# The stretch between the recurrence and the experts of a fused decoder layer: expert choice in two parts, counts in fp16, slot products on ScalarE

**Trace summary.** One profiled execution on the slowest core, in us unless ns is written; L12 is line 12 of the kernel. 1 busy time (PEld: TensorE's weight loads), 2 busy tenths in 40 slices (PEclk: granted clock), 3 DMA queues, 4 the chain that ended last, 5 costly groups with the idle time before them and its releaser, 6 DMA issues.

```text
span 502.0 us, 13436 instructions
## 1 busy us (share of the span) xinstructions
PE 403.6 (80%) x4678; PEld 308.6 (61%) x4678; DVE 382.4 (76%) x1575; ACT 235.6 (47%) x803; POOL 139.0 (28%) x207
## 2 busy tenths in 40 slices
PE   7979899899999999999999766118999999998000
PEld 4535666687877878778787655116677767776000
DVE  5676878988879788797887636785789888894184
ACT  1553166433333332333333124334998888962053
POOL 0031332211213121121211220154134554413284
PEclk9988999999999999999999778557999999999655
DMA  8950129010111102011020000006544565101482
GB/s 286 358 177 1 33 68 300 21 46 1 43 41 31 52 0 73 10 31 52 0 76 1 24 1 24 22 27 215 171 134 147 191 214 198 48 7 48 136 290 104
DMA packets 38238, 46.49 MB, mean 93 GB/s; under 512 B 4283, under 2 KB 32702, under 8 KB 38202
## 3 DMA queue, kind: packets, MB, share of 16 engines
q1 hardware_dynamic: 34474, 35.93, 21.9%
q0 software_dynamic: 3200, 9.40, 5.9%
q10 hardware_dynamic: 528, 0.69, 0.5%
HBM read 35.04 MB, written 11.01 MB: 92 GB/s over the span
## 4 chain that ended last, share of the span: by engine, by line
PE 39%; DVE 29%; issue 12%; ACT 11%; POOL 4%; DMA 3%; ACTq 0%; SPq 0%; DVEq 0%; POOLq 0%
PE bank L758 38%; DVE h L1142 3%; DVE mb L1133 3%; DVE ub L1131 3%; ACT arena L676 2%; ACT arena L667 2%; ACT arena L705 2%; DVE h L1145 2%; DVE hist L1143 2%; DVE st L1205 1%; ACT kp L676 1%; DVE vp L1480 1%; DVE tm L1174 1%; DVE mb L1134 1%; DVE arena L1535 1%
## 5 line engine op out<-in xcount | busy, mean ns | idle before, releaser
L549 ACT ACTIVATE rzb<-bank 128x32 f32<-128x32 f32 x128 | 25.4, 199 | 103.0 <-PE bank L758 101.7
L758 PE MATMUL bank<-h,whp 128*128 128x32 f16 x1143 | 62.1, 184 | 5.2 <-DVE h L1142 2.6
L1131 DVE TENSOR_TENSOR_SCAN ub<-rzb,bank 128x32 f32<-128x32 f32 x128 | 28.0, 218 | 38.8 <-ACT rzb L549 37.7
L758 PE MATMUL bank<-arena 128*128 128x320 f16 x384 | 56.2, 304 | 1.4 <-DVE arena L1527 1.4
L758 PE MATMUL bank<-arena,kp 128*128 128x320 f16 x384 | 54.5, 299 | 0.0
L758 PEld LDWEIGHTS bank<-h,whp 128*128 128x128 f16 x1143 | 41.7, 96 | 15.5 <-DVE h L1145 3.5
L552 ACT ACTIVATE nb<-ub 128x16 f32<-128x16 f32 x128 | 27.9, 218 | 48.1 <-DVE ub L1131 48.1
L758 PEld LDWEIGHTS bank<-arena 128*128 128x128 f16 x384 | 37.7, 100 | 16.4 <-DVE arena L1527 1.6
L758 PEld LDWEIGHTS bank<-hsb,at_w 66*64 66x64 f32 x256 | 24.9, 135 | 34.6 <-DVE hsb L1137 23.0
L758 PEld LDWEIGHTS bank<-arena,kp 128*128 128x128 f16 x384 | 37.4, 98 | 14.1
L758 PE MATMUL bank<-hsb,at_w 66*64 66x16 f32 x256 | 36.5, 218 | 7.3 <-DVE hsb L1137 7.1
(11 more groups left out here) (209 smaller groups left out, 935.9 us busy)
## 6 DMA issues: line engine op xcount, KB each, us to landing
wbuf<-in_w SPq DMA_DIRECT2D x16, 1024.0 KB
ybuf<-zero POOLq DMA_DIRECT2D x8, 512.0 KB, 7.4
wbuf<-ybuf SPq DMA_DIRECT2D x16, 256.0 KB, 5.5
xin_t<-in_xT SPq DMA_DIRECT2D x16, 128.0 KB, 2.3
arena<-in_ctxT SPq DMA_DIRECT2D x4, 512.0 KB, 7.0
xfin_t<-in_xT SPq DMA_DIRECT2D x16, 128.0 KB, 2.2
xres<-in_xtok SPq DMA_DIRECT2D x16, 128.0 KB, 2.1
x_d<-x SPq DMA_DIRECT2D x8, 256.0 KB, 2.3
```

The source lines that it names most:

```text
L549: nc.scalar.activation(od(rzb[:]), RZ[j][:, s * 2 * B:(s + 1) * 2 * B], ACT.Sigmoid).then_inc(q["r_ready"], 1)
L758: return nc.tensor.matmul(out_, lhsT, rhs, start=start, stop=stop, skip_group_check=True)
L1131: nc.vector.tensor_tensor_scan(ub[:], rzb[:, 0:2 * B], NS[j][:, s * 32:s * 32 + 32], 0.0, ALU.mult, ALU.add).then_inc(q["npre_ready"], 1)
```

**Timings so far.**

| | us |
|---|---|
| three runs | 501.08, 504.72, 508.35 |
| median | 504.72 |
| the profiled execution | 503.91 |
| its span, first to last instruction | 502.0 |
| mean granted TensorE clock | 0.908 of full speed |

**Reference program.**

```python
S = 2048; C = int(1.25 * S / 8)                      # 320
logits = xf @ gate_w + gate_b
probs = softmax(logits, axis=1)
topk_p, topk_i = top_k(probs, 2)
topk_pn = topk_p / sum(topk_p)                       # weights of the two choices
mask = one_hot of topk_i                             # S x 8
rank = cumsum(mask, axis=0)                          # place in the expert's list
slot = where(mask & (rank <= C), rank - 1, C)        # over capacity: dropped
idx = buf[:, :C]                                     # the inverse: token of each slot
h = relu(einsum('ecd,edh->ech', x[idx], w1) + b1)    # 256 -> 1024
out = einsum('ech,ehd->ecd', h, w2) + b2             # 1024 -> 256
final.at[idx].add(out * weight)
```

**Patch.** Five edits, all between the recurrence and the experts, and one in where constants are stored.

1. `soften` no longer sums, inverts and multiplies: the choice and the weights are taken from the unnormalised exponentials. The MAX8 half of `choose` becomes `largest`, which also takes the wait for `ract`. For tiles 0 to 11, `largest` stands between `var_2(6)` and `logits(6, 0)`, and the index half behind `residual(7, 1)`.
2. `msk`, `cum`, `pre`, `suf` and the three selections are fp16, and so is `keep`. The selections move from `consts` (1,048 columns left) to `iota` (664 columns).
3. `hit` is computed by ScalarE, in 16 activations (both choices of one tile, 48 elements, scaled by the token number), ahead of `w_high(0, 0, .)`; GpSimd's two instructions go. TensorE waits for `hit_ready` before each of its first 16 products.
4. Each indirect DMA of a gather has its own semaphore (six in all); `rows_T` waits for the first before its first transpose, for the second before its third, and for the third before its fourth.
5. RT_EXP and RT_CUM follow the new count of steps (13 for 19).

```diff
-        iota16 = sb("iota16", [P, P + E * CT], F16)
+        iota16 = sb("iota16", [P, 4 * P + E * CT + E * TILES], F16)
+        lanes, steps = iota16[:, 0:P], iota16[:, 4 * P:4 * P + E * CT]
+        below, upto, under = (iota16[:, i * P:(i + 1) * P] for i in (1, 2, 3))
+        keep = iota16[:, 4 * P + E * CT:]
...
-        msk = sb("msk", [P, E, TILES])
-        cum = sb("cum", [P, E, TILES])
-        pre = sb("pre", [P, E, TILES])
-        suf = sb("suf", [P, E, TILES])
+        msk = sb("msk", [P, E, TILES], F16)
+        cum = sb("cum", [P, E, TILES], F16)
+        pre = sb("pre", [P, E, TILES], F16)
+        suf = sb("suf", [P, E, TILES], F16)
...
-            for j in range(2):
-                w = slice(j * TILES, (j + 1) * TILES)
-                pool.wait_ge(q["hi1_ready"], j + 1)
-                pool.tensor_tensor(hit[:, w, :], hi1[:, w, :], con("tok").unsqueeze(2).to_broadcast([P, TILES, E * CT]),
-                                   ALU.mult).then_inc(q["hit_ready"], 1)
...
-                        bounds_check=S - 1, oob_is_err=False).then_inc(q[f"xe{e % 2}"], 16)
+                        bounds_check=S - 1, oob_is_err=False).then_inc(q[f"xe{e % 2}{c}"], 16)
...
+            act.wait_ge(q["hi1_ready"], 2)
+            for k in range(TILES):
+                pair = [ap.rearrange("p (j k) c -> p j k c", j=2)[:, :, k, :] for ap in (hit, hi1)]
+                nc.scalar.activation(pair[0], pair[1], ACT.Copy, scale=con("tok")[:, k:k + 1]).then_inc(q["hit_ready"], 1)
 
             for p in range(4):
                 w_high(0, 0, p)
...
-            for i, name in enumerate(("le", "diag", "lt")):
-                last = mm(bank[0][:, 0:E * TILES], con(name), flat[i], i == 0, i == 2)
+            for i, sel in enumerate((below, upto, under)):
+                last = mm(bank[0][:, 0:E * TILES], sel, flat[i], i == 0, i == 2)
             last.then_inc(q["rmm"], 1)
...
-                if n % TILES == 0:
-                    pe.wait_ge(q["hit_ready"], n // TILES + 1)
+                if n < TILES:
+                    pe.wait_ge(q["hit_ready"], n + 1)
...
-                pe.wait_ge(q[f"xe{j}"], 16 * CT * (i + 1))
...
+                        if h <= c < 2:
+                            pe.wait_ge(q[f"xe{j}{c + h}"], 16 * (i + 1))
                         last = nc.tensor.transpose(bank[h][:, c * P:c * P + m], xe[j][0:m, c, h * P:(h + 1) * P], ident[0:m, 0:m])
...
+
+            def largest(a, b, part):
+
                 dve.wait_ge(q["ract"], part + 1)
-                then(nc.vector.tensor_reduce(mx[:, t], pe_[:, t, :], AX.X, ALU.add))
-                then(nc.vector.reciprocal(mx[:, t], mx[:, t]))
-                then(nc.vector.tensor_tensor(pe_[:, t, :], pe_[:, t, :], bk(mx[:, t]), ALU.mult))
-
-            def choose(a, b):
-
                 for k in range(a, b):
                     last = nc.vector.max(top[:, k, :], pe_[:, k, :])
                 then(last)
+
+            def choose(a, b):
+
                 for k in range(a, b):
                     last = nc.vector.max_index(topi[:, k, :], top[:, k, :], pe_[:, k, :])
                 then(last)
...
-            choose(0, TILES - 4)
             decay(c, NS[0])
             ret_low(c)
             stats_2(c - 1)
             var_2(c - 1)
+            largest(0, TILES - 4, 0)
             for j in range(2):
                 logits(c - 1, j)
                 norm_2(c - 1, j)
             residual(c, 0, (NS[1], RZ[1]))
             residual(c, 1, (NS[1], RZ[1]))
+            choose(0, TILES - 4)
             stats_2(c)
             var_2(c)
             logits(c, 0)
             logits(c, 1)
             soften(TILES - 4, TILES, 1)
+            largest(TILES - 4, TILES, 1)
             choose(TILES - 4, TILES)
...
-RT_EXP = (2, 9)
-RT_CUM = 19
+RT_EXP = (2, 6)
+RT_CUM = 13
```

More of the change, by code:

```diff
@@ L54 @@
 for _name, _w in (("ident", P), ("cosq", N), ("sinq", N), ("cosk", N), ("sink", N), ("mask", N),
-                  ("le", P), ("diag", P), ("lt", P), ("slot0", E * TILES), ("keep", E * TILES),
+                  ("slot0", E * TILES),
                   ("iota", E), ("tok", TILES), ("perm", P)):
@@ L270, in mk_decoder_kernel @@
                  "stat2 var2 eps2 rstd2 lg_ready x2_ready rt ract rmm "
-                 "zrow x2_st hi_ready hi1_ready hit_ready ws_ready ix_ready imm imm_read gix_ready xe0 xe1 w1l0 w1l1 w2l0 w2l1 xtr_ready xhi_ready xlo_ready h_mm h32_ready h_hi h_lo y_mm wsq_ready wnsum wnrm_ready winv_ready wscl_ready w_hi w_lo yT_ready ytr_ready yt_ready yst0 yst1 "
+                 "zrow x2_st hi_ready hi1_ready hit_ready ws_ready ix_ready imm imm_read gix_ready xe00 xe01 xe02 xe10 xe11 xe12 w1l0 w1l1 w2l0 w2l1 xtr_ready xhi_ready xlo_ready h_mm h32_ready h_hi h_lo y_mm wsq_ready wnsum wnrm_ready winv_ready wscl_ready w_hi w_lo yT_ready ytr_ready yt_ready yst0 yst1 "
                  "yl0 yl1 yl2 yl3 yl4 yl5 yl6 yl7 c_w c_even c_odd c_b stat3 var3 eps3 neg3 pow3 rstd3 o_ready ost0 ost1 ost2")
@@ L1447, in _ @@
             then(nc.vector.tensor_tensor(msk[:], oh[0][:], oh[1][:], ALU.add))
-            then(nc.vector.tensor_tensor_scan(cum[:].rearrange("p e k -> p (e k)"), con("keep"), msk[:].rearrange("p e k -> p (e k)"),
+            then(nc.vector.tensor_tensor_scan(cum[:].rearrange("p e k -> p (e k)"), keep, msk[:].rearrange("p e k -> p (e k)"),
                                               0.0, ALU.mult, ALU.add))
@@ L1476, in _ @@
                 nc.vector.tensor_tensor(hi1[:, w, :], hi[:, j, :].unsqueeze(2).to_broadcast([P, TILES, E * CT]),
-                                        iota16[:, P:].unsqueeze(1).to_broadcast([P, TILES, E * CT]), ALU.is_equal).then_inc(q["hi1_ready"], 1)
+                                        steps.unsqueeze(1).to_broadcast([P, TILES, E * CT]), ALU.is_equal).then_inc(q["hi1_ready"], 1)
             flat_lo = lo[:].rearrange("p j k -> p (j k)")
@@ L1480, in _ @@
                 nc.vector.tensor_tensor(lo1[:, n:n + 8, :], flat_lo[:, n:n + 8].unsqueeze(2).to_broadcast([P, 8, P]),
-                                        iota16[:, 0:P].unsqueeze(1).to_broadcast([P, 8, P]), ALU.is_equal).then_inc(q["ix_ready"], 1)
+                                        lanes.unsqueeze(1).to_broadcast([P, 8, P]), ALU.is_equal).then_inc(q["ix_ready"], 1)
             def norms(e, j, bk=1):
@@ L1628, in _constants @@
     put("mask", np.where(u >= v, 0.96875 ** np.maximum(u - v, 0).astype(np.float64), 0.0) * RET_DOWN)
-    b, tl = np.arange(P) // ST, np.arange(P) % ST
-    put("le", (b[:, None] <= b[None, :]).astype(f))
-    put("diag", ((b[:, None] < b[None, :]) | ((b[:, None] == b[None, :]) & (tl[:, None] <= tl[None, :]))).astype(f))
-    put("lt", (b[:, None] < b[None, :]).astype(f))
     put("slot0", np.tile(np.repeat(np.arange(E) * CT * P - 1.0, TILES), (P, 1)))
-    put("keep", np.tile(np.tile((np.arange(TILES) > 0).astype(f), E), (P, 1)))
     put("iota", np.tile(np.arange(E, dtype=f), (P, 1)))
@@ L1639, in _constants, with _small_numbers @@
     return c
+def _small_numbers():
+    import numpy as np
+    b, tl = np.arange(P) // ST, np.arange(P) % ST
+    rows = lambda v: np.tile(v, (P, 1))
+    return np.concatenate([rows(np.arange(P)), b[:, None] <= b[None, :],
+                           (b[:, None] < b[None, :]) | ((b[:, None] == b[None, :]) & (tl[:, None] <= tl[None, :])),
+                           b[:, None] < b[None, :], rows(np.arange(E * CT) * P),
+                           rows(np.tile(np.arange(TILES) > 0, E))], axis=1).astype(np.float16)
 def _bias_selection():
@@ L1677 @@
         "bsel": _bias_selection(),
-        "iota": np.tile(np.concatenate([np.arange(P), np.arange(E * CT) * P]).astype(np.float16), (P, 1)),
+        "iota": _small_numbers(),
         "W_hhT": a[p + "W_hh"].T,
```

**Estimate beforehand.** A single thread going from engine to engine ahead of the experts was taken as the bound; A 0.75 + B 0.65 + C 0.70 + D 1.29 + E 0.76 = 4.15 us, 503.91 to 499.76, plus 0.81: 500.6 us; range 497.2 to 504.3.

**Effect.** Run time went down by 0.68%.

| | before | after |
|---|---|---|
| median of the runs beside each other (20 each), us | 502.9 | 499.52 |
| profiled execution, us | 503.91 | 498.95 |
| span, us | 502.0 | 497.2 |
| mean granted clock of the profiled execution | 0.908 | 0.904 |

The ratio is 0.9932 with a 95% interval of 0.9912 to 0.9951: 3.4 us less, 2.5 to 4.4. A second series of the same kernel gave 0.9925 (0.9894 to 0.9957). The forecast was 4.15 us less, 0.8%, and a time of 500.6 us.

What follows compares the result with a forecast made beforehand.

Steps and rivals of the forecast that it cites:

- What bounds the kernel: Ahead of the experts, work is a single thread going from engine to engine; gains made there arrive at the end undiminished.
- A: Choice of tiles 0 to 11: MAX8 and index pieces moved into VectorE's holes, so `decay` comes 0.75 us earlier.
- the spare for the indices: Indices of 1.77 us put into the 2.01 us `stats_2(7)` waited for `back(7)`, fitting with 0.24 to spare.
- B: Choice of the last four tiles: three removed VectorE instructions plus one hand-over, with nothing covering them, save 0.65 us.
- C: Ranks: fp16 products save about 1.1 us on TensorE, partly covered by VectorE's two `norm_2`; gain 0.70 us.
- The price of zero for fp16 counts: The four counts in fp16 on VectorE: no faster pace expected; bound 0.3 us.
- D: Slot products: with GpSimd's work gone, two slow `lo1` instructions of four each lose 0.645 us; gain 1.29 us.
- The bound from above: ScalarE's 16 activations with no overlap at all, 0.26 us each, done by 329.6.
- the break-even: Last `hit` must be there by 329.4 for TensorE's last quarter of slot products, or 0.245 us per activation.
- The rival with 0.34 us each: ScalarE's token products end last at 0.34 us each; the slot-product gain is lost, total gain 2.65, 502.1 us; chance 0.15.
- E: First gather: three transposes done before the third indirect DMA's rows land, three remaining behind it; gain 0.76 us.
- the clock comes or goes at another place: TensorE's clock rise near 345 us comes with 12 more or no hidden products at half speed: 1.6 us either way; chance 0.14.

Runs made afterwards that it cites:

- e1: Changed kernel with the token products back on GpSimd in two instructions, TensorE waiting for them twice; 499.87 us.
- e3: Changed kernel with 32 ScalarE activations instead of 16, the added ones writing a scratch tile nobody reads; 509.22 us.
- e5: Changed kernel with unread filler products on TensorE behind the slot products and in the transposes' pauses, third gather awaited ahead of the fifth transpose; ratio to kernel before 0.9879.
- e9: The kernel of e5 with only the nine fillers behind the slot products, the pauses among and behind the transposes left empty; 498.88 us.
- e11: The kernel of e5 once more, unedited, for a second profile; 502.89 us.
- e7: Changed kernel with all three gathers of an expert awaited ahead of its first transpose; 499.92 us.
- e12: The kernel of e5 with fillers multiplying 128 rows of weights with keys instead of 96 rows of ones with zeros; median 496.74 us, ratio to kernel before 0.9856.

**Why the prediction was right, step by step.**

**The number.** 499.52 us lies in the range of 497.2 to 504.3, and the difference is within 2%, which had a chance of 0.90. The range was generous: its low end counts down from 503.91 us and its high end up from the median of 504.72, and its 7 us are twice the change. What makes the forecast right is the terms below, not the time.

**What bounds the kernel:** confirmed. The experts' stretch kept its length (116.13 and 116.00 us before, 116.00 and 116.11 after), so what was saved ahead of it arrived. The fourteen added waits in the loop cost nothing that shows, as taken.

**A, 0.75 us forecast, 0.73 measured.** By the mechanism told: `decay` came to stand behind TensorE. Two things differ. The MAX8 ended at 306.23 and GpSimd at 306.51, yet `logits` started at 306.62, 0.08 us later than its usual hand-over. And TensorE's `back(7)` took 1.27 us instead of 1.82, since the clock fell in the middle of it; there the index rows, not TensorE, ended last (no idle time ahead of 310.33). The forecast was that TensorE would still be last by 0.2 us. In e1, e3, e5, e9 and e11 the clock was down earlier and `back(7)` took 2.11 to 2.15 us. VectorE's row of `stats_2(7)` in e1, and TensorE's window from 307 to 310 us (stretch, length, busy us and instructions, granted clock, DMA share, GB/s), first of e1, then of the changed kernel:

```profile
309.95 0.89 DVE L1210 BATCH_NORM_STATS2 st<-bank 128x6 f32<-128x128 f32 x4 [0.77 <-PE bank L762]
...
307.00:310.00 3.00, 2.15 (x8) 0.50 0.26 87
...
307.00:310.00 3.00, 1.19 (x8) 0.95 0.26 87
```

VectorE did wait 0.7 to 0.8 us in these five, so the spare for the indices is real only while the clock is down. The same runs have 8.84 to 8.89 us from `decay` to `stats_2(7)`, where the changed kernel has 7.38 and the kernel before 7.66 and 7.77. The place of the clock's fall thus moves this stretch by 1.5 us, twice term A, and no run shows whether the kernel before has such executions too.

**B, 0.65 forecast, 0.66 measured,** in all profiles with the edit; it has no run of its own, and rests on the three instructions being gone from a place where VectorE was last.

**C, 0.70 forecast, 0.78 measured.** The cover by `norm_2` was seen rightly. With TensorE out of the way `ov` also overlaps the end of `norm_2` by 0.08 us, as neighbours on VectorE do. The price of zero for fp16 counts was wrong by 0.07 us: `pre`, whose three tensors are fp16 without a broadcast, took 0.22 us instead of 0.29 (it stands in the row ahead of C's, 1.67 against 1.74).

**D, 1.29 forecast, 1.27 measured,** shown by e1. The step that failed stands beside it: the price of an activation. I took 0.15 us from a pair of one-column activations; the measured pace is 0.23 (3.70 / 16), and 0.32 us is what one lasts. The bound from above (0.26 us, no overlap, done by 329.6) held the pace, but it was itself behind the 329.4 that the prediction needed, and the break-even, 0.245, stood only 0.014 above the pace. The edit was hidden by luck, not by the distance from 0.15 to 0.245. The rival with 0.34 us each had the duration nearly right and the pace wrong, since activations overlap. The estimate of 0.34 from the Trainium skill (ScalarE: Activation LUTs, section Rules for kernel authors) agrees with the 0.32 us that one lasts, and not with the 0.23 at which they follow.

**E, 0.76 forecast, 0.83 measured,** shown by e7 (0.84).

**What the sum left out.** The first profile's further gains were a start of `rotate` 1.1 us earlier, which is within that start's spread, and 0.3 us at `back(7)` (the clock), and the losses 0.5 us behind the first hidden product and 0.6 in the tail. The measured ratio (2.5 to 4.4 us less) holds the five terms but its middle, 3.4, is 0.9 below their 4.3. The stretch behind the first hidden product, 0.1 to 1.2 us longer in all eight profiles of the changed kernel and its variants without fillers, takes part of it. It is the clock's rise, which came 4.3 us behind the first product in both profiles of the changed kernel and 3.2 and 2.9 us behind it in those of the kernel before: the rival "the clock comes or goes at another place" was right in kind and a third of the price. Why it comes later is open, and two profiles of the kernel before are few: e7 put the transposes back in one piece and got 6.06 us, between the two, and e9 had them in pieces and got 5.76. The rest is within the interval.

**What to carry to other kernels.**

Before moving small work to an idle engine, work out the pace from a row of the same width and kind, not from the smallest pair there is, and compute the pace at which the other engine becomes the last; here 16 activations were within a tenth of it, and a sum that takes the lower price as certain hides that. Work put into a hole is free as long as the engine that made the hole is as slow as in the trace, and a hole that depends on the clock can close. A saving on an engine counts only up to the cover beside it: 1.2 us on TensorE gave 0.8.

**What the runs showed of the hardware that was not expected.**

Four VectorE instructions ran at 1.22 us each once GpSimd was silent, and two of them at 1.86 with it, 0.64 us apiece for GpSimd instructions that read and write other tiles. Activations of 48 fp16 elements last 0.32 us and follow one another in 0.225. A VectorE comparison of 128 fp16 elements with a scalar per partition lasts 0.25 us and follows in 0.165, so that 32 of them are slower than four of 1,024 with broadcast operands. TensorE stayed at 0.50 through 8 us of unbroken products, most of them with zeros on 96 rows, and 3 us of hidden products behind them (e11); with the same fillers it came up 3.6 us behind the first of them in e5. It came up some 2.7 us behind the first filler in the one profile with fillers of data on 128 rows (e12), between 2.9 and 4.3 us behind the first hidden product in e11 and ten others, and 5.4 us behind it in e3.
